# Attention and FFN layer: a third bank for scores, maxima turned later, inputs turned through the queries' bank

## What was changed

The score banks become three: heads 0, 3 and 6 use the first bank, 1, 4 and 7 the second, 2 and 5 the queries' bank (s even, u = 1) or the keys' bank (s odd, u = 0). In u = 0 heads 0 to 2 are issued together and the others one step earlier. The maxima of a block are turned behind the first scores of the next unit, and no longer at the end of their own. From the second pair on, the inputs are turned into the queries' bank: the first block at the end of the unit before, the second behind heads 0 to 2. ScalarE's copies follow that order, its layer norm of the next pair moves from the start of u = 0 to step 7 of the u = 1 before, and the FFN's weights are turned in later steps.

```diff
+HEADS = ({0: (0, 1, 2), 2: (3,), 3: (4,), 4: (5,), 5: (6,), 6: (7,)}, {0: (0, 1), **{k: (k,) for k in range(2, 8)}})
-WEIGHT_STEPS = {(2, 1): {6: 0, 9: 1}, (3, 0): {5: 2, 8: 3}}
+WEIGHT_STEPS = {(2, 1): {8: 0, 10: 1}, (3, 0): {8: 2, 10: 3}}
+def score_bank(s, hk):
+    return (bank_s[0], bank_s[1], bank_q if s % 2 == 0 else bank_k)[hk % 3]
 def transposes(b, J):
     ...
-    wait(pe, nm_t_out, 2 * J - 3)
+    if J > 0:
+        wait(pe, q_rest_s, J)
+        wait(pe, s_max, 8 * (2 * J - 4) + 6)
+    if J == 3:
+        pe.wait_ge(w_trans_out, 2)
+    dst = bank_q if J > 0 else bank_tr
     ...
 def scores(hk, s):
-    wait(pe, s_max, 8 * s + hk - 1)
-    out = bank_s[hk % 2]
+    if hk < 2:
+        wait(pe, s_max, 8 * s + hk - 1)
+    elif hk > 2:
+        wait(pe, s_max, 8 * s + hk - 2)
+    elif s % 2 == 0:
+        wait(pe, q_rest_s, min(s // 2 + 2, NPAIR))
+    else:
+        wait(pe, v_out, min((s + 3) // 2, NPAIR))
     ...
+    out = score_bank(s, hk)
 def maxima(s, J):
     wait(pe, nm_ready, s + 1)
-    wait(pe, act_t_out, min(2 * J + 2, NB))
+    pe.wait_ge(act_t_out, 2)
 # TensorE, body(J), step k of unit u
-if k < 8 and has_s:
-    scores(k, s)
+if has_s:
+    for hk in HEADS[u].get(k, ()):
+        scores(hk, s)
+if k == 0 and u == 0 and 0 < J < NPAIR:
+    transposes(1, J)
+if k == 0 and 0 <= s - 1 < NB:
+    maxima(s - 1, J)
 ...
-if k in (2, 3):
+if k in (2, 3) and J == 0:
     transposes(k - 2, J)
 ...
-if has_s:
-    maxima(s, J)
+if u == 1 and J + 1 < NPAIR:
+    transposes(0, J + 1)
 # TensorE, transpose_weights(m)
+pe.wait_ge(s_max, 8 * (2 if m < 2 else 3) + 6)
 # ScalarE, body(J)
-if u == 0 and has_a and J > 1:
-    normalise(J, 0)
-    normalise(J, 1)
 for k in range(1, 12):
+    if 0 <= s - 1 < NB and k == 1:
+        max_rows(s - 1)
+    if u == 0 and 0 < J < NPAIR and k == 1:
+        empty_transposes(J, 1)
     ...
-    if u == 0 and has_a and k in (2, 3):
-        empty_transposes(k - 2)
+    if (J, u) == (0, 0) and k in (2, 3):
+        empty_transposes(J, k - 2)
     ...
+    if u == 1 and 0 < J < NPAIR - 1 and k == 7:
+        normalise(J + 1, 0)
+        normalise(J + 1, 1)
     ...
-if has_s:
-    max_rows(s)
+if u == 1 and J + 1 < NPAIR:
+    empty_transposes(J + 1, 0)
```

More of the change, by code:

```diff
@@ L436, in transposes @@
                 wait(pe, act_t_out, 2 * J + b)
-                wait(pe, nm_t_out, 2 * J - 3)
+                if J > 0:
[4 more added lines that the diff above has]
+                dst = bank_q if J > 0 else bank_tr
                 for c in range(4):
                     src = ctx_in[:, J % 2, b, :] if c < 2 else xn[:, b, :]
-                    mm = pe.transpose(bank_tr[:, c * P:(c + 1) * P], src[:, (c % 2) * P:(c % 2 + 1) * P], ident[:])
+                    mm = pe.transpose(dst[:, c * P:(c + 1) * P], src[:, (c % 2) * P:(c % 2 + 1) * P], ident[:])
                 mm.then_inc(act_t_done, 1)
@@ L478, in scores @@
             def scores(hk, s):
-                wait(pe, s_max, 8 * s + hk - 1)
-                out = bank_s[hk % 2]
+                if hk < 2:
[6 more added lines that the diff above has]
+                    wait(pe, v_out, min((s + 3) // 2, NPAIR))
+                    if s == NB - 1:
+                        pe.wait_ge(xq_t_out, 1)
+                out = score_bank(s, hk)
                 rows = slice(0, SCORE_ROWS)
@@ L658, in transpose_xq @@
                 wait(pe, xq_t_out, g)
+                if g == 1:
+                    pe.wait_ge(s_max, 8 * NB - 2)
                 if g == 2:
@@ L734, in body, with empty_transposes @@
             def body(J):
-                def empty_transposes(b):
+                def empty_transposes(J, b):
                     wait(act, act_t_done, 2 * J + b + 1)
                     wait(act, v_proj, J)
-                    nc.scalar.activation(act_t[:, :, b * P:(b + 1) * P], bank_tr.rearrange("p (c t) -> p c t", c=4),
+                    nc.scalar.activation(act_t[:, :, b * P:(b + 1) * P],
+                                         (bank_q if J > 0 else bank_tr).rearrange("p (c t) -> p c t", c=4),
                                          ACT.Copy).then_inc(act_t_out, 1)
@@ L1105, in maximum @@
                 wait(dve, s_done, 8 * s + hk + 1)
-                bank = bank_s[hk % 2]
+                bank = score_bank(s, hk)
                 nc.vector.tensor_reduce(neg_max[:, 0:3, hk:hk + 1], bank[:, 0:192].rearrange("p (a b) -> p a b", a=3), AX.X,
```

## The computation

```python
# x, ctx: (16 blocks, 128 tokens, 256); 32 query heads and 8 key heads of 8 columns
def attn(hidden, ssm):                       # hidden = layernorm(x), ssm = ctx
    q = heads(concat([ssm, hidden], -1) @ Wq, 32)
    k, v = heads(hidden @ Wk, 8), heads(hidden @ Wv, 8)
    sk, sv = heads(ssm @ Wsk, 8), heads(ssm @ Wsv, 8)
    scores = q @ [sk, k] / sqrt(8) + alibi   # each key head serves 4 query heads
    scores = where(mask, scores, -inf)       # windows of 64 (ssm) and 32 keys
    return (softmax(scores) @ [sv, v]) @ Wo
x = x + attn(layernorm(x), ctx)
h = gelu(bitlinear(layernorm(x), w1))        # ternary weights, 8-bit activations
x = x + bitlinear(h, w2)
```

## Where the time went without the edit

| what | value |
|---|---|
| time, median of 3 runs (range) | 324.05 us (323.69 to 326.66) |
| the profiled execution: time, span | 322.88 us, 320.9 us |
| PE (TensorE matmul) busy | 255.3 us, 80% |
| DVE (VectorE) busy | 231.6 us, 72% |
| ACT (ScalarE) busy | 184.2 us, 57% |
| POOL (GpSimd) busy | 129.8 us, 40% |
| chain that ended last | PE 36%, DVE 26%, ACT 10%, DMA 9%, SPq 7%, POOL 6%, issue 5% |
| granted TensorE clock, 120 to 240 us | 1.00 of full |

### Profiler output for the unedited kernel

How to read it: one execution, slowest core, us unless ns; L and a number is a source line. 1 busy time by engine, 2 the same in 40 slices (tenths; PEclk the granted TensorE clock), 3 DMA queues, 4 the chain that set the end, 5 groups by cost and what they waited for, 6 DMA issues and landing times.

```text
span 320.9 us, 8588 instructions
## 1 busy us (share of the span) xinstructions
PE 255.3 (80%) x3356; PEld 191.8 (60%) x3362; DVE 231.6 (72%) x684; ACT 184.2 (57%) x296; POOL 129.8 (40%) x215
## 2 busy tenths in 40 slices
PE   0775749498879789979979987997778777998995
PEld 0554537376656576667657666765556555676773
DVE  5161665739757977786797778679899955989772
ACT  3160562966557647654673765565534658676872
POOL 8501306724402270530260071039747541695431
PEclk9998756877999799999999999999999989999999
DMA  8945995964751432243044025004200000011111
GB/s 241 231 134 158 343 223 144 243 151 132 172 149 55 115 88 62 58 130 82 5 133 133 5 80 141 16 26 140 72 8 6 0 5 2 16 50 35 51 49 65
DMA packets 25655, 31.68 MB, mean 99 GB/s; under 512 B 3120, under 2 KB 21808, under 8 KB 25136
## 3 DMA queue, kind: packets, MB, share of 16 engines
q1 hardware_dynamic: 24512, 30.16, 35.0%
q10 hardware_dynamic: 1104, 0.98, 1.0%
HBM read 16.79 MB, written 3.15 MB: 62 GB/s over the span
## 4 chain that ended last, share of the span: by engine, by line
PE 36%; DVE 26%; ACT 10%; DMA 9%; SPq 7%; POOL 6%; issue 5%; ACTq 1%; POOLq 0%; DVEq 0%
PE psum L564 7%; DVE neg_max L1109 6%; PE psum L451 5%; PE psum L464 4%; DVE neg_max L1107 3%; ACT probs L786 3%; DMA q_aug<-nm_rows 3%; DMA q_aug<-in_L_ffn_w_dram 3%; PE psum L695 3%; PE psum L705 3%; PE psum L440 3%; PE psum L683 2%; SPq L420 2%; DVE ffn_s L1332 2%; DVE turned L1130 2%
## 5 line engine op out<-in xcount | busy, mean ns | idle before, releaser
L786 ACT ACTIVATE probs<-psum 128x512 f32<-128x512 f32 x128 | 71.3, 596 | 53.2 <-PE psum L516 47.5
L1107 DVE TENSOR_REDUCE neg_max<-psum 128x3 f32<-128x192 f32 x128 | 44.4, 347 | 39.7 <-PE psum L489 38.9
L1109 DVE TENSOR_REDUCE neg_max<-psum 128x2 f32<-128x320 f32 x128 | 61.3, 479 | 0.0
L973 POOL TENSOR_TENSOR q_split<-wq_both,q_split 64x1024 bf16<-64x1024 f32 x7 | 14.9, 2126 | 99.0 <-ACT q_split L759 99.0
L516 PE MATMUL psum<-q_aug,k_aug 121*128 121x128 bf16 x384 | 37.7, 225 | 9.3 <-DMA q_aug<-nm_rows 4.8
L484 PE MATMUL psum<-k_aug,q_aug 118*128 118x64 bf16 x128 | 26.0, 203 | 15.8 <-DVE neg_max L1109 8.8
L451 PE MATMUL psum<-act_t,wq_both 128*128 128x256 f32 x128 | 35.8, 422 | 3.1 <-ACT act_t L740 2.5
L516 PEld LDWEIGHTS psum<-q_aug,k_aug 121*128 121x128 bf16 x384 | 25.7, 100 | 20.4 <-ACT probs L786 9.0
L487 PE MATMUL psum<-k_aug,q_aug 118*128 118x160 bf16 x128 | 30.7, 242 | 0.0
L489 PE MATMUL psum<-k_aug,q_aug 118*128 118x160 bf16 x128 | 30.7, 241 | 0.0
L451 PEld LDWEIGHTS psum<-act_t,wq_both 128*128 128x128 f32 x128 | 25.5, 212 | 8.1 <-ACT act_t L740 3.9
(11 more groups left out here) (123 smaller groups left out, 542.7 us busy)
## 6 DMA issues: line engine op xcount, KB each, us to landing
q_aug<-q_split SPq DMA_DIRECT2D x48, 128.0 KB
k_aug<-k_split SPq DMA_DIRECT2D x48, 92.0 KB
q_aug<-in_q_const_dram SPq DMA_DIRECT2D x3, 1280.0 KB, 10.1
k_aug<-in_k_const_dram SPq DMA_DIRECT2D x3, 920.0 KB, 14.8
ctx_in<-in_ctx_dram SPq DMA_DIRECT2D x8, 256.0 KB, 3.8
q_aug<-in_L_ffn_w_dram SPq DMA_DIRECT2D x2, 1024.0 KB, 9.2
out_dram<-k_aug SPq DMA_DIRECT2D x16, 128.0 KB, 1.7
v_stage<-v_scratch SPq DMA_DIRECT2D x8, 192.0 KB
```

The costliest lines, as they stand in the source:

```text
L786: nc.scalar.activation(probs[:, t % 2, grp, :], bank_t[grp % 2], ACT.Exp).then_inc(exp_done, 1)
L1107: nc.vector.tensor_reduce(neg_max[:, 0:3, hk:hk + 1], bank[:, 0:192].rearrange("p (a b) -> p a b", a=3), AX.X, ALU.max, negate=True)
L1109: nc.vector.tensor_reduce(neg_max[:, 3:5, hk:hk + 1], bank[:, 192:512].rearrange("p (a b) -> p a b", a=2), AX.X, ALU.max, negate=True).the ...
```

## Timing with the edit

Slower: a run takes 3.4% more time than it did.

The changed kernel takes 335.75 us (median, 334.85 to 336.36), the kernel before, run beside it, 323.87 us. The ratio is 1.0344, with a 95% interval of 1.0282 to 1.0407: slower, by about 12 us. Medians here are of all runs of a kernel; ratios are of its fast runs alone, those not more than 1.5% above its fastest.

A forecast was written before the change was run, and what follows sets the result against it. It took TensorE to bound a pair's first unit and VectorE the second. A gain of 1.7 us in seven pairs, 12 us, less 1 us for weights, left about 11 us: 313 us, range 304 to 321 us.

The forecast's parts named there:

- the layer norm moved costs at most its busy time, 1.09 us a pair: ScalarE's normalisation, 1.09 us, moves into the second unit's end, ahead of the emptying; half of it may come back.
- the weights may cost 1 us once: The FFN's weights, turned later and behind maxima, may cost 1 us once in the whole kernel.
- 2.1 us go between the turned maxima and the projection: First unit, turned maxima to queries' projection: of 5.44 us, 3.3 remain as maxima, values and three heads; 2.1 less.
- the forecast of 1.1 to 2.1: Gain expected in each pair of units, in us, after the layer norm's move; 1.7 was taken.
- The second, from which nothing was expected: Second unit of a pair, set by VectorE: it keeps its order, head 2 behind the projection, so no gain.
- the third bank and the late maxima let TensorE win that time: TensorE does heads 0 to 2 and both input turnings (0.47 us each) before the turned maxima, where it waited.
- all seven pairs are alike: From about 60 to 240 us one 27.3 us pair repeats; 1.7 us in seven pairs gives 12 us.
- The way to a slower kernel, 333 us: Norm's 1.09 us and two emptyings delay turned maxima: 1 us in seven pairs, 2 for weights; slower had chance 0.08.

## Looking back

### Why the prediction was wrong

It forecast 313 us, faster; measured were 335.75 us against 323.87. The main cause that the runs show is an instruction that was moved ahead of its own input: ScalarE's layer norm of the next pair now waits for factors that VectorE and GpSimd finish only at the end of the units (2, 1) and (3, 1), 3.26 and 6.24 us, and ScalarE's exponents, and TensorE behind them, wait with it. In the kernel before, moving the layer norm alone cost 6.0 us (329.24 against 323.22). In the changed kernel, having the factors ready earlier gave 6.3 us back (329.43). That is about half of the loss. The rest is less settled: with the factors early, the weights back in their old steps and the maxima turned ahead of the second block of inputs gave another 10.0 us (319.43), and the kernel is then ahead of the one before, since its steady pairs are shorter.

- **That the layer norm moved costs at most its busy time, 1.09 us a pair: the step that failed.** It was priced by its length and its place in a steady pair, where it indeed costs nothing (27.28 us a pair with the norm alone moved, 27.32 before). In two of the seven pairs its input is late. The trace of the kernel before told so, ahead of the steady pair that was read: GpSimd finished the factors of unit (3, 1) at 114.44 us, and the norm came behind them at 114.81; the exponents of step 7, ahead of which the change puts it, had begun at 109.34.
- **That the weights may cost 1 us once: too small as far as is known.** In unit (2, 1) two parts of weights, their copies, two blocks of inputs and the maxima stand in a row from 84.64 to 92.63 us, at a granted clock of 0.53. With the weights alone put back, the copy of the maxima of that unit lagged by 6.24 us and not by 11.03. With the factors early, putting the weights back and turning the maxima ahead of the second block of inputs took the kernel from 329.43 to 319.43 us. The share of each of the two in that is open: alone in the changed kernel they gave 333.54 and 332.74 us, which can't be told from it by their ratios.
- **That 2.1 us go between the turned maxima and the projection: right as far as it reached.** 5.44 us became 3.15. Of these 2.3 us a pair kept 1.2 (27.32 to 26.12), inside the forecast of 1.1 to 2.1 and under its 1.7. (The lower end, 2.1 less the whole 1.09, comes to 1.0.) Between the copies of the maxima the first unit went from 14.11 to 12.52 us. The second, from which nothing was expected, went from 13.21 to 13.60. In the first, the next work after the projection, the transposed scores, now waits for the maxima's rows, whose DMA takes 4.21 us from its issue; before, those scores began 6.22 us after that issue (147.54 less 141.32), behind the first part of the projection.
- **That the third bank and the late maxima let TensorE win that time: not by themselves.** With them, and the inputs turned and normalised as before, a pair took 27.33 us and the kernel 326.04 us. The gain came only when the inputs were turned ahead as well, which takes the norm, the turning and the emptying out of the way of the projection. Whether that would win the time without the third bank was not tried.
- **That all seven pairs are alike: wrong, and the reason behind the first two.** Seven times 1.2 us would be 8.4; four pairs won 4.70 us (a lag of 17.08 us became 12.38), and the pairs ahead of them lost 17.08.
- **The way to a slower kernel, 333 us, was near in time, but mostly by luck.** It priced 1 us in each of seven pairs, for the norm and the emptied inputs ahead of the maxima, and 2 us for the weights; in truth the steady pairs won and two units lost over 6 us each. The order that it named did cost in the early units: with the maxima turned first, the copy of block 0's maxima lagged by 0.68 us and not by 2.61.

With the factors early, the weights in their old steps and the maxima first, and all of the change's idea kept, the kernel takes 319.43 us, 0.9890 (0.9849 to 0.9931) of the kernel before.

### What to carry to other kernels

When an instruction moves forward on an engine that works in order, price it by when its inputs are ready at the new place, in every round of the loop and not only in a steady one: its own length says nothing of what queues up behind it. Rounds that carry one-time work (here statistics, factors and weights in the second and third pair) are read separately, line by line. And when something is taken out of the way ahead of a wait, look at which other producer, here a DMA under load, then ends that wait.

### What the runs showed of the hardware

- The rows' DMA (24 KB) took 4.21 us from its issue in the changed kernel's steady pair, in a stretch where the DMA engines were 56% busy with SyncE's keys and values, and 2.35 us for the last block, from 269.79, when little else was moving (a DMA share of 0.04). From the windows and the chain:

```profile
157.00:161.00 4.00, 4.00 (x70) 3.08 (x61) 3.79 (x12) 0.64 (x2) 0.00 (x0) 1.00 0.56 156
```

```profile
269.79 2.35 DMA q_aug<-nm_rows
```

ScalarE issues it and SyncE the others, and that did not keep it apart. The Trainium skill, "DMA: Bandwidth & Descriptors", section "Issuing engines are not separate DMA queues", says that DMAs issued by ScalarE, SyncE or GpSimd run on the same 16 DMA engines and interleave; these two times agree, though no run changes the load alone.

- GpSimd's power for the layer norm's factors, on 128 partitions in f32, took 0.72 us for 2 columns, 1.04 for 4 (in the kernel with the factors made in two steps) and 1.67 for 8, in GpSimd's timelines: it grows with the columns, and eight blocks' factors in one go are 0.63 us later than four.
